# Graph attention layer on one core: the small loads move from the scalar queue to the sync queue, behind three pieces of x

**Profile.** The page is one execution under the profiler, slowest core; times in us unless marked ns, Lnnn a source line. Parts: engine busy times, 40 slices in busy tenths (PEclk is TensorE's granted clock), DMA queues, the critical chain, the costliest instruction groups (busy, mean ns, idle before and its releaser), DMA issues.

```text
span 203.2 us, 5677 instructions
## 1 busy us (share of the span) xinstructions
PE 194.8 (96%) x2239; PEld 178.9 (88%) x2239; DVE 194.6 (96%) x299; ACT 171.7 (84%) x283; POOL 20.3 (10%) x46
## 2 busy tenths in 40 slices
PE   6999999999999999999999999999999999999990
PEld 6989889999889899999999999999999999999980
DVE  2899999999999999999999999999999999999974
ACT  2399999999997899999943999999818999997751
POOL 1698012000000000100010010000100100010040
PEclk9999999999999999999999999999999999999998
DMA  5999999999999999999999999999999999997002
GB/s 157 404 415 405 409 410 409 423 403 410 409 408 404 408 406 410 406 410 406 409 406 412 413 409 407 410 406 409 407 412 410 407 410 403 412 406 290 0 0 110
DMA packets 21084, 75.50 MB, mean 372 GB/s; under 512 B 2484, under 2 KB 2752, under 8 KB 20800
## 3 DMA queue, kind: packets, MB, share of 16 engines
q1 hardware_dynamic: 19440, 69.74, 86.3%
q0 software_dynamic: 1184, 5.26, 6.4%
q10 hardware_dynamic: 432, 0.13, 0.3%
HBM read 73.01 MB, written 2.11 MB: 370 GB/s over the span
## 4 chain that ended last, share of the span: by engine, by line
PE 84%; DVE 12%; DMA 2%; issue 1%; SPq 0%; DVEq 0%
PE ps L459 55%; PE ps L462 28%; DVE w L859 4%; DVE bst L752 3%; DMA xs<-in_x 2%; DVE w L775 1%; DVE mv L758 1%; PE ps L461 1%; DVE gs L866 1%; DVE shift L765 0%; DVE both L949 0%; DVE cqp L782 0%; DVE cp L821 0%; DVE both L962 0%; DVE cqp L785 0%
## 5 line engine op out<-in xcount | busy, mean ns | idle before, releaser
L459 PE MATMUL ps<-gs,w 128*128 128x258 f16 x1024 | 173.6, 273 | 0.4 <-DVE mean_rows L879 0.2
L462 PE MATMUL ps<-gs,w 128*128 128x129 f16 x1024 | 172.9, 220 | 0.0
L859 DVE SCALAR_TENSOR_TENSOR w<-cp,cqp,ring 128x1024 f32<-128x1024 f32 x100 | 123.7, 1295 | 0.0
L459 PEld LDWEIGHTS ps<-gs,w 128*128 128x128 f16 x1024 | 99.9, 98 | 14.2 <-issue 0.8
L462 PEld LDWEIGHTS ps<-gs,w 128*128 128x128 f16 x1024 | 100.0, 98 | 0.4
L597 ACT ACTIVATE junk<-ring 128x2048 bf16<-128x2048 int32 x52 | 98.8, 1904 | 1.9 <-issue 1.9
L859 DVE SCALAR_TENSOR_TENSOR w<-cp,cqp,xs 128x1024 f32<-128x1024 f32 x24 | 29.7, 1298 | 0.0
L597 ACT ACTIVATE junk<-xs 128x2048 bf16<-128x2048 int32 x12 | 22.9, 1909 | 0.6 <-issue 0.6
L664 ACT COPY both<-ps 128x516 f32<-128x516 f32 x12 | 6.4, 599 | 13.1 <-PE ps L462 13.1
L340 POOL TENSOR_SCALAR w<-xs,rstd,shift 128x128 f32<-128x128 f32 x24 | 11.9, 508 | 6.0 <-DVE shift L765 5.5
L587 ACT ACTIVATE gs<-hs,vf 128x129 f16<-128x129 f32 x32 | 11.3, 395 | 0.1
(11 more groups left out here) (91 smaller groups left out, 93.7 us busy)
## 6 DMA issues: line engine op xcount, KB each, us to landing
ring<-in_adjT SPq DMA_DIRECT2D x104, 512.0 KB, 16.0
xs<-in_adjT SPq DMA_DIRECT2D x24, 512.0 KB, 16.3
cp<-c_scratch POOLq DMA_DIRECT2D x1, 1536.0 KB, 10.8
both<-in_x POOLq DMA_DIRECT2D x3, 512.0 KB, 7.5
out<-en POOLq DMA_DIRECT2D x3, 512.0 KB, 7.2
xs<-in_x SPq DMA_DIRECT2D x4, 256.0 KB, 4.6
xs<-in_x SPq DMA_DIRECT2D x1, 1024.0 KB, 7.0
xm<-in_x POOLq DMA_DIRECT2D x1, 512.0 KB, 12.8
```

Of the source, the lines that this page charges most:

```text
L459: nc.tensor.matmul(ps[:, i, 0:2 * D], hi, gs[:, jb, :], start=(jb == 0), stop=False)
L462: last = nc.tensor.matmul(ps[:, i, 0:D], lo, gs[:, jb, 0:D], start=False, stop=(jb == T - 1))
L859: nc.vector.scalar_tensor_tensor(w[:, jb % WR, :], cp[:, bass.ds(s * SC, SC)], cqp[:, jb, 1:2], slots(n, 1)[:, 0, :], ALU.max, ALU.mult).t ...
```

**Old kernel.**

| quantity | value |
|---|---|
| time, median of 3 runs | 204.66 us (204.63 to 205.05) |
| the profiled execution's own time, and its span | 204.98 us, 203.2 us |
| TensorE busy | 194.8 us (96% of the span) |
| VectorE busy | 194.6 us (96%) |
| ScalarE busy | 171.7 us (84%) |
| chain that ended last, by engine | TensorE 84%, VectorE 12%, DMA 2% |
| mean granted TensorE clock | 0.997 |
| DMA | 75.50 MB, 372 GB/s over the span |

**Computes.**

```python
h = jnp.maximum(_layernorm(x, axis=-1), 0.0)      # normalise the rows, then relu
h = h @ W
s1 = h @ a1                                       # a1, a2: the halves of a
s2 = h @ a2
e = leaky_relu(s1[:, None] + s2[None, :], negative_slope=0.2)
scores = where(adj > 0, e, -9e15)
attention = softmax(scores, axis=1)
out = x + elu(attention @ h)
```

**Patch.** x comes in six pieces and no longer five: the last, of 16 tiles of 128 columns, becomes two of 8. The sync queue issues three pieces of x, then a, wT and W, then the other three pieces and the adjacency. The scalar queue issues no load. On TensorE, the product of wT and a moves from ahead of six filling multiplications and the first `turn` to behind that `turn`, and so do its waits for the loads.

```diff
-    CHUNK = (4, 4, 4, 4, 16)
+    CHUNK = (4, 4, 4, 4, 8, 8)
+    W_AT = 3
...
             for c in range(C):
+                if c == W_AT:
+
+                    sp.dma_start(a_sb[:, :], a).then_inc(a_in, 16)
+                    sp.dma_start(wT_sb[:, :], wT).then_inc(w_in, 16)
+                    sp.dma_start(ww[:, H0:H1], W).then_inc(w_in, 16)
                 b = slice(at, at + CHUNK[c])
                 sp.dma_start(xs[:, b, :], x_v[:, b, :]).then_inc(x_in[c], 16)
...
+            pe.wait_ge(consts_ready, 1)
+            keep_warm(WARM_TURN[0])
+            turn(0)
             pe.wait_ge(w_in, 32)
             pe.wait_ge(a_in, 16)
             nc.tensor.matmul(ps[:, 7, 0:2], wT_sb[:, :], a_sb[:, :], start=True, stop=True).then_inc(wa_mm, 1)
-            pe.wait_ge(consts_ready, 1)
-            keep_warm(WARM_TURN[0])
-            turn(0)
             keep_warm(WARM_TURN[1])
...
             nc.scalar.preload_act_table_set("natural_log_exp_and_others")
-            act.dma_start(a_sb[:, :], a).then_inc(a_in, 16)
-            act.dma_start(wT_sb[:, :], wT).then_inc(w_in, 16)
-            act.dma_start(ww[:, H0:H1], W).then_inc(w_in, 16)
```

**Estimate beforehand.** From about 28 us gap-free TensorE was taken to set the end, moving with the opening. Of 0.4 us earlier landing, half was lost: 204.66 - 0.2 = 204.45 us as written, range 203.9 to 205.2.

**Effect.** Slower: a run takes 0.79% more time than it did.

The changed kernel takes 206.36 us (median of 6 runs, 205.81 to 207.21), the kernel before 204.77 us (median of its 6 runs); the ratio is 1.0079, 95% interval 1.0055 to 1.0104. It is slower by 1.6 us, and the forecast range ended at 205.2 us. The profiled execution of the changed kernel took 206.21 us with a span of 204.5 us (before: 203.2), at a mean granted clock of 0.995 (before: 0.997).

What follows compares the result with a forecast made beforehand.

Steps and rivals of the forecast that it cites:

- one for one: From about 28 us TensorE is fed without gaps, so the end moves by as much as the opening stage does.
- the second piece of x lands 0.4 us sooner: Opening, VectorE's wait for x: with the scalar queue's packets behind three pieces, that landing comes 0.4 us earlier.
- half of the gain is lost on TensorE's branch: Opening, from TensorE's second turn to the exponentials VectorE awaits: filling multiplications do not move, so 0.2 us stays.
- splitting the last piece of x brings nothing: Opening, last piece of x: no gain from cutting it in two, since VectorE did not wait for it.
- the way to the other side: Opening: fourth piece of x or W lands at 9.4 us, VectorE stands 0.8 us, time about 205.4 us; slower given 0.20.

**Why the prediction was wrong.**

The main cause of the slowdown: the change makes the stream of adjacency tiles late by 0.59 MB in the first 14 us (277 GB/s in place of 319), and that stream runs at 409 GB/s from there to 180 us in both kernels, so it never catches up. ScalarE's test of the last two tiles starts at 190.77 us in place of 188.21 us, and the output copies stand behind it on ScalarE. Before, this path had about 1.2 us to spare (table below), and now it sets the end. Shown by taking 2 MB of tiles out of the stream: the changed kernel then took 204.41 us and the kernel before 204.54 us, where the whole ones take 206.36 and 204.77 us.

Point by point:

- That TensorE is fed without gaps, and the end so moves with the opening stage, one for one. This is the step that failed. In the profiled pair TensorE did start its main work 0.48 us earlier (22.36 for 22.84 us), and the span still grew by 1.3 us. A gap-free TensorE says that it sets the end, not by how much. Beside it stood a stream of loads at full rate from 14 to 180 us, and in the kernel before ScalarE's copy of the first quarter, which stands behind the last tiles' test, had waited only 0.26 us for TensorE. That second path and its slack were never put into the sum.
- That the second piece of x lands 0.4 us sooner without the scalar queue's packets beside it. VectorE's wait of 0.59 us for it vanished in all four traces with the loads moved. But it vanished too in two traces with the loads still on the scalar queue: with the split alone, where the statistics of the second group start at 5.25 us, and with the three one-row loads, where they start at 5.28 us. It was 1.24 us, with a start at 6.22 us, in the kernel before with 2 MB less to load. That landing differs by a microsecond from one execution to another, and one pair of traces does not size it. With those 2 MB out of both kernels the changed one was 0.13 us ahead, within the intervals: whatever the opening gains is small.
- That half of the gain is lost on TensorE's branch, behind the filling multiplications, down to exponentials for which VectorE waits. Wrong place. In the kernel before VectorE did not wait for them: they end at 13.59 us, and its own statistics ran to 13.60 us. In the changed kernel TensorE's second group of transposes came 0.83 us earlier. What took gain back was a new wait of VectorE for the fifth piece of x: 0.73 us, and 1.25 us where the last 16 tiles of x came as one piece. (The sum itself, 204.66 less 0.2, is 204.46 and not 204.45.)
- That splitting the last piece of x brings nothing, since VectorE did not wait for it. It looked at the reader of x alone. With the split alone the rate over 14 us was 9 GB/s lower and the last test 1.24 us later. The time, 204.76 us, is not clearly different (ratio 1.0013, 0.9991 to 1.0036). With the small loads moved as well, the kernel took 206.36 us with the split and 205.47 us without it.
- That the fourth piece of x or W might land late, with 205.4 us, as the way to the other side. The right instinct, that loads behind other loads come later, but it was followed to VectorE's next wait and not to the far end of the queue.

By medians the split alone costs 0.2 us, the moved loads alone 0.9 us, and both 1.6 us. Each interval is about 0.4 us to either side, so the runs do not say whether the parts add. The profiles say which path each kernel ended on. In the four whose end TensorE sets, the span is the start of its main work plus 180.3 us; in the four whose end ScalarE sets, it is the start of the last test plus 13.7 to 13.8 us. The two sums, with the later one as the end:

| kernel | GB/s, 0 to 14 us | main work starts, us | + 180.3 | last test starts, us | + 13.75 | span, us |
|---|---|---|---|---|---|---|
| before | 319 | 22.84 | 203.1 | 188.21 | 202.0 | 203.2 |
| before, 2 MB less | 318 | 23.29 | 203.6 | 186.79 | 200.5 | 203.6 |
| changed, 2 MB less | 280 | 23.08 | 203.4 | 186.57 | 200.3 | 203.4 |
| changed, last of x cut by partitions | 235 | 25.34 | 205.6 | 191.23 | 205.0 | 205.7 |
| split alone | 310 | 22.28 | 202.6 | 189.45 | 203.2 | 203.2 |
| before, three issue slots more | 298 | 22.74 | 203.0 | 189.42 | 203.2 | 203.2 |
| changed, without the split | 294 | 23.26 | 203.6 | 190.03 | 203.8 | 203.8 |
| changed | 277 | 22.36 | 202.7 | 190.77 | 204.5 | 204.5 |

Both constants are read from these same profiles, one execution of each kernel, and the spans of the kernel before alone range from 202.3 to 203.9 us over its runs beside the experiments. Still, the table tells three things. One for one with the opening is right as long as TensorE sets the end. The kernel before had 1.2 us to spare on the other path (203.2 less 202.0). And a span that stays can hide a loss: with the split alone TensorE would have been done at 202.6 us, and the stream held the end at 203.2 us. Of the 0.6 us that the changed kernel without the split lost in its profile, 0.4 us is its later opening by these sums.

The last test moved by 2.56 us where the deficit accounts for 1.4. The rest arose after 184 us, where the stream runs out: the same 0.59 MB were still missing there (1.00 MB still to move before, 1.59 MB after), and they came at less than the full rate (before 320 and 182 GB/s in the two stretches of 2 us from 184 us on, after 391, 309 and 94 GB/s in three). Why this running out took longer is not settled.

The Trainium skill (DMA: Bandwidth & Descriptors, Issuing engines are not separate DMA queues) says that loads issued by different engines run on the same 16 DMA engines and interleave, and that a second issuer saves only the time of issuing. The trace agrees as far as it goes: the three small issues took 0.43 us each, and three slots of 0.30 us alone brought the rate from 319 to 298 GB/s. In this opening, where each piece of 256 KB is itself issued in 0.43 us, the saved time shows in the rate. In the time of the kernel the three slots alone show no clear difference (204.89 us, ratio 0.9994 to 1.0028).

**What to carry to other kernels.**

Before moving loads in a kernel whose main stream runs at full rate, compare the landing of its last tile with the use of it, and follow what else waits for that tile: here a side task on ScalarE, with the output copies queued behind it. Bytes not moved in the first microseconds of such a stream are missing at its end, here 0.59 MB, whatever the engines gained meanwhile. Here the small loads were better off on a queue that is not the stream's (moving them cost 0.9 us). Add up each path to the end by itself, since the span shows only the later one. And one pair of traces does not size an opening: in two executions with the same opening, of the changed kernel with and without 2 MB less to load, TensorE's main work started 0.7 us apart (22.36 and 23.08 us).

**What the runs showed of the hardware.**

Loading 1 MB of x as two loads of 64 partitions each, one behind the other in one queue, kept the DMA engines at a share of 1.00 to 1.05 and delivered 276 and 224 GB/s, against 296 and 374 GB/s in the same stretches with one load of 128 partitions. The Trainium skill (SBUF — State Buffer, Door 1: The DMA port swizzle) says that a load's bandwidth depends on how many of the 16 memory ports its partitions reach, and by its map partitions 0 to 63 reach eight. The trace agrees in direction, with 224 in place of 374 GB/s at about the same busy share and with other loads in the same stretches; no run here varied the partitions otherwise.

A load of 128 rows took 0.43 us to issue on the sync queue, whether it carried 1 KB (a) or 256 KB (a piece of x), a load of a single row of 8 bytes 0.30 us: in these loads the bytes did not matter, and the rows only in part.
